# A GRU recurrence on 8 cores: parts of 40 and 24 sequences, the new state's shares issued in parts in even steps

### What does this kernel compute?

```python
# 512 sequences of 200 items, D = 128, 100 classes, everything float32
x = emb[item_seq]; mask = item_seq != 0; h = zeros(512, 128)
for t in range(200):
    mx = x[:, t] @ W + b_i                       # three gates: z, r, candidate
    mh = h @ U + b_r
    z  = sigmoid(mx[:, :D] + mh[:, :D])
    r  = sigmoid(mx[:, D:2*D] + mh[:, D:2*D])
    hh = tanh(mx[:, 2*D:] + r * mh[:, 2*D:])
    h  = where(mask[:, t, None], z * h + (1.0 - z) * hh, h)
out = softmax(h @ Wout + bout)
```

### What was edited?

The two parts become 40 and 24 sequences wide (they were 32 and 32) for the scans, the r sigmoids, tanh, nzc and h. In even steps from step 8 on, the matmuls of the new state's shares for r and for the candidate are issued once for each part, and the first part waits only for the first part of nzc or h; in odd steps they stay whole. The share of z stays whole in all steps. The gathers of tiles 8 and above wait for the second scan of a step, where they waited for zh of that step.

```diff
+FIRST = 40
-        scanned_early = sb("scanned_early", [P, SEQS])
+        scanned_early = sb("scanned_early", [P, 2 * (SEQS - FIRST)])
-        scanned_first = bank[6][:, 0:SEQS]
-        HALF = SEQS // HALVES
-        assert SEQS == HALVES * HALF and HALVES == 2
+        scanned_first = bank[6][:, 0:2 * FIRST]
+        assert HALVES == 2 and 0 < FIRST < SEQS
+        part = [slice(0, FIRST), slice(FIRST, SEQS)]
+        part_pairs = [slice(0, 2 * FIRST), slice(2 * FIRST, 2 * SEQS)]
         def half(tensor, i):
-            return tensor[:, i * HALF:(i + 1) * HALF]
+            return tensor[:, part[i]]
         def pairs(tensor, i):
-            return tensor[:, i * 2 * HALF:(i + 1) * 2 * HALF]
+            return tensor[:, part_pairs[i]]
+        def divided(t):
+            return t >= 2 * GROUP and t % TILE_STEPS == 0
...
                 if q == AT_ONCE:
                     pool.wait_ge(s_r_second, 1)
+                elif q >= GATHERS:
+                    pool.wait_ge(s_pre, HALVES * (gather_after(q) + 1))
                 elif q >= SINGLES:
                     pool.wait_ge(s_shares, SHARES * gather_after(q) + 1)
...
             def new_share(t):
-                pe.wait_ge(s_shares, SHARES * t)
-                by_columns(step_cols(r_bank, t), minus_U[:, :], nzc[:, :], False, True).then_inc(s_reset, 1)
-                pe.wait_ge(s_h, HALVES * t)
-                by_columns(cand_h_step(t), gate(U_sb, 2), h[:, :], False, True).then_inc(s_r_and_share, 1)
+                if divided(t):
+                    pe.wait_ge(s_shares, SHARES * t - 1)
+                    by_columns(half(step_cols(r_bank, t), 0), minus_U[:, :], half(nzc, 0), False, True)
+                    pe.wait_ge(s_shares, SHARES * t)
+                    by_columns(half(step_cols(r_bank, t), 1), minus_U[:, :], half(nzc, 1), False, True
+                               ).then_inc(s_reset, 1)
+                    pe.wait_ge(s_h, HALVES * t - 1)
+                    by_columns(half(cand_h_step(t), 0), gate(U_sb, 2), half(h, 0), False, True)
+                    pe.wait_ge(s_h, HALVES * t)
+                    by_columns(half(cand_h_step(t), 1), gate(U_sb, 2), half(h, 1), False, True
+                               ).then_inc(s_r_and_share, 1)
+                else:
+                    pe.wait_ge(s_shares, SHARES * t)
+                    by_columns(step_cols(r_bank, t), minus_U[:, :], nzc[:, :], False, True).then_inc(s_reset, 1)
+                    pe.wait_ge(s_h, HALVES * t)
+                    by_columns(cand_h_step(t), gate(U_sb, 2), h[:, :], False, True).then_inc(s_r_and_share, 1)
                 by_columns(step_cols(z_bank, t), gate(U_sb, 0), h[:, :], False, True).then_inc(s_update, 1)
```

### Where does the old version spend its time?

One profiled execution on the slowest core, in us unless ns is written; L12 is line 12 of the kernel. 1 busy time (PEld: TensorE's weight loads), 2 busy tenths in 40 slices (PEclk: granted clock), 3 DMA queues, 4 the chain that ended last, 5 costly groups with the idle time before them and its releaser, 6 DMA issues.

```text
span 330.3 us, 10606 instructions; the slowest of 8 cores (327.6 to 330.3 us)
## 1 busy us (share of the span) xinstructions
PE 317.3 (96%) x3738; PEld 210.0 (64%) x3738; DVE 230.0 (70%) x1419; ACT 244.9 (74%) x1207; POOL 95.8 (29%) x110
## 2 busy tenths in 40 slices
PE   7899999999999999999999999999999999999994
PEld 5666666666666666666666666666666666666662
DVE  2567777677767777777767776777767776777774
ACT  4477777777777777777777777777777777777764
POOL 5423323233232232332323323223233232332200
PEclk9999999999999999999999999999999999999998
DMA  3100000000100000000000000000000000000000
GB/s 76 34 26 26 18 27 19 24 28 18 27 21 22 26 19 26 25 18 27 19 26 24 20 26 18 23 28 18 26 22 21 26 18 28 25 18 26 19 2 4
DMA packets 4055, 7.77 MB, mean 24 GB/s; under 512 B 2146, under 2 KB 2402, under 8 KB 4002
## 3 DMA queue, kind: packets, MB, share of 16 engines
q0 software_dynamic: 3200, 6.56, 6.8%
q1 hardware_dynamic: 658, 0.52, 0.8%
q10 hardware_dynamic: 144, 0.00, 0.0%
HBM read 7.05 MB, written 0.03 MB: 21 GB/s over the span
## 4 chain that ended last, share of the span: by engine, by line
PE 82%; DVE 10%; ACT 3%; issue 2%; DMA 2%; ACTq 0%; DVEq 0%
PE bank L313 50%; PE bank L300 27%; DVE bank L499 5%; PE bank L315 3%; ACT gated L433 3%; DVE bank L502 3%; DVE zh L508 2%; DMA x<-emb,row 1%; PE bank L308 1%; DMA items_sb<-items 1%; PE bank L286 0%; PE bank L400 0%; ACT exps L455 0%; DVE nzc L512 0%; PE bank L402 0%
## 5 line engine op out<-in xcount | busy, mean ns | idle before, releaser
L269 POOL DMA_INDIRECT x<-emb,row x100 | 94.5, 945 | 213.1 <-DVE nzc L512 206.9
L499 DVE TENSOR_TENSOR_SCAN bank<-gated,bank 128x64 f32<-128x64 f32 x200 | 59.0, 295 | 93.0 <-ACT gated L433 92.4
L300 PE MATMUL bank<-xT,W_sb 128*128 128x256 f32 x288 | 100.7, 431 | 0.0
L433 ACT ACTIVATE gated<-bank 128x32 f32<-128x32 f32 x200 | 40.1, 201 | 66.2 <-PE bank L315 64.9
L313 PE MATMUL bank<-h,U_sb 128*64 128x64 f32 x796 | 88.6, 234 | 0.0
L315 PE MATMUL bank<-h,U_sb 128*64 128x64 f32 x796 | 88.6, 234 | 0.0
L313 PEld LDWEIGHTS bank<-zh,U_sb 128*64 128x64 f32 x398 | 38.0, 134 | 67.6 <-DVE zh L508 66.8
L512 DVE SCALAR_TENSOR_TENSOR nzc<-z,bank 128x32 f32<-128x32 f32 x398 | 72.9, 189 | 0.0
L439 ACT ACTIVATE bank<-bank 128x32 f32<-128x32 f32 x398 | 71.7, 183 | 0.1
L313 PE MATMUL bank<-zh,U_sb 128*64 128x64 f32 x398 | 65.4, 246 | 6.4 <-DVE zh L508 0.8
L315 PE MATMUL bank<-zh,U_sb 128*64 128x64 f32 x398 | 65.4, 246 | 0.0
(11 more groups left out here) (57 smaller groups left out, 248.6 us busy)
## 6 DMA issues: line engine op xcount, KB each, us to landing
x<-emb,row POOLq DMA_INDIRECT x100, 2.5
W_sb<-W SPq DMA_DIRECT2D x1, 192.0 KB
U_sb<-U SPq DMA_DIRECT2D x1, 192.0 KB
items_sb<-items SPq DMA_DIRECT2D x1, 50.0 KB, 2.4
Wout_sb<-Wout SPq DMA_DIRECT2D x1, 50.0 KB
probs_out<-probs SPq DMA_DIRECT2D x1, 25.0 KB, 1.8
both<-b_both ACTq DMA_DIRECT2D x1, 3.0 KB, 2.2
bout_sb<-bout SPq DMA_DIRECT2D x1, 0.4 KB
```

The costliest lines, as they stand in the source:

```text
L269: pool.indirect_dma_start(x[:, q, :], None, emb, bass.IndirectOffsetOnAxis(row[:, q:q + 1], 0)).then_inc(s_x[q % GATHERS], 16)
L300: return pe.matmul(cols, gate(W_sb, n), xT[g % 2][:, :], start=False, stop=False, skip_group_check=True)
L433: act.activation(half(r, 0), half(step_cols(r_bank, t), 0), ACT.Sigmoid).then_inc(s_r_and_share, 1)
L499: dve.tensor_tensor_scan(scanned(t, 0), pairs(gated, 0), pairs(cand_step(t), 0), 0.0, ALU.mult, ALU.add).then_inc(s_pre, 1)
```

### What were the times without the change?

| what | value |
|---|---|
| median of 3 runs (lowest to highest) | 330.71 us (330.68 to 331.53) |
| profiled execution: its own time | 332.07 us |
| profiled execution: span of the slowest core | 330.3 us (the cores: 327.6 to 330.3) |
| busy share: TensorE matmul, weight load | 96%, 64% |
| busy share: VectorE, ScalarE, GpSimd | 70%, 74%, 29% |
| granted TensorE clock over the span | 0.996 of full speed |
| chain of waits: TensorE, VectorE, ScalarE | 82%, 10%, 3% |

### Did it help?

The edit saved 1.4% of the run time.

| | before | after |
|---|---|---|
| median, us | 331.12 (4 runs) | 327.08 (4 runs, 326.91 to 327.66) |
| ratio, with 95% interval | | 0.9862 (0.982 to 0.9904) |
| spans of the eight cores, profiled run | 327.6 to 330.3 us | 322.9 to 325.1 us |
| executed instructions of TensorE, matmul and weight load each | 3738 | 4506 |
| an undivided step (average) | 1.578 us | 1.570 us |

By the medians the kernel became 1.2% faster, about 4 us; the ratio in the table is not that of the medians and shows 1.4%: one of the four runs before took 334.69 us, where the others took 330.68 to 331.53 us. The ratios leave out runs in a slower state, in which cores of one die had a lower clock (one of the four with the odd steps divided, at 421.14 us). The averages of this text are taken from the starts of the first scan in steps 9 to 187 of core 0, even and odd steps apart.

What follows compares the result with a forecast made beforehand. The prediction took a ring of 1.58 us a step, filled by no engine, as the bound. Divided steps cost 0.045 us less, undivided 0.035 us more: 96 x -0.045 + 104 x 0.035 = -0.7 us, so 330.0 us, range 325.0 to 334.5.

Steps and rivals of the forecast that it cites:

- The ring: Steady part, 1.58 us a step that no engine fills: second nzc, new share, first r sigmoid, first scan, tanh, nzc.
- The charge of 0.035 us a step for the longer first part: First scan grows from 64 to 80 elements, tanh and nzc right behind also grow a little: 0.035 us more each step.
- The saving of 0.08 us in a divided step: Behind the second nzc, 24 columns instead of 64 are left in 96 of 200 steps: pair of passes 0.08 us shorter.
- The candidate's share gains as much from the parts of h: On TensorE in divided steps, the candidate's share was to gain as much, 0.08 us, from the parts of h.
- The earlier gather release is worth nothing: The gathers' earlier release was taken to be off the ring and worth nothing.
- The strongest way to the other side: In divided steps, four more weight loads and passes queue behind the keep share: 0.04 us gained, not 0.08, so 333.8 us.

### Why the time was within the range and the sum behind it was wrong

The kernel went from 331.12 to 327.08 us (ratio 0.9862, 0.982 to 0.9904), and two parts of the change made it faster. Uneven parts alone, with the shares whole in every step, gave 329.55 us against 331.35 us. Dividing the shares in the even steps as well led from there to 327.08 us, 2.5 us less (2.9 us by the averages of the steps). The prediction of 330.0 us expected almost no change, with a range of 325.0 to 334.5 us. That the time was inside this range is luck in part: the range was wide, and two terms missed in opposite directions, a charge that was a gain and a saving that was under half its size.

**The ring.** The prediction said that no engine is full and that the steps turn in a ring from the second nzc over the new share, the first r sigmoid, the first scan, tanh and nzc back. That there is such a ring held: a step took 1.578 us before, and what shortened the ring showed in the step. That tanh and nzc stand on it with their first parts did not hold, as follows.

**The charge of 0.035 us a step for the longer first part.** This step failed, in its sign. It assumed that the first tanh starts right behind the first scan and that the second nzc only waits behind the first. The ring in truth went through the second part: the second tanh waits for the second scan, and the second scan ends after both scans, whose sum (64 + 64 or 80 + 48 elements) stays the same. The trace has it: a first scan of 80 elements took 33 ns longer, 328 for 295 ns, and the first nzc started 0.58 us behind the start of that scan in place of 0.55 us. But the second scan ended 0.48 us behind that start in both kernels, the second tanh began 0.03 us later in both, and it and the second nzc were each 7 to 10 ns shorter with 24 sequences than with 32. So TensorE took up the share 0.95 us behind the scan in place of 0.96 to 0.97 us. The slack lay in the first part, and a smaller second part shortened tanh and nzc at the end of the ring, by 0.016 us. The first r sigmoid does lie on the ring with its first part, and gave half of that back: 208 ns with 40 sequences for 200 ns with 32. With uneven parts and nothing divided a step took 1.570 us, 0.008 us less than before, where 0.035 us more was charged: over 200 steps a gain of 1.7 us in place of a loss of 7 us.

**The saving of 0.08 us in a divided step.** The mechanism was right and the size was not: a divided step took 0.031 us less than an undivided one (1.539 and 1.570 us), 3 us over 96 steps in place of 7.7 us. Two causes are in the trace.

First, of the work behind the second nzc it was the spacing of its two passes that shrank, from 0.11 to 0.06 us, and some of that was given back because the first of them started 0.02 us behind its weight load and not with it. From that weight load to the start of the last pass it took 0.081 us in place of 0.108 us (medians, core 0). What follows the last pass hardly shrank, by 6 ns: the r sigmoid starts 0.27 us behind the start of that pass with 64 columns (152.36 to 152.63 before) and with 24 columns (152.99 to 153.26 after). The Trainium skill, page "TensorE: Matmul & The Clock Gate", section "Single matmul latency", has the time of one warm bf16 matmul as (398 + N) / 2.4 ns, most of it independent of the columns N; by it, as an estimate for these float32 passes, 40 columns fewer are worth 17 ns. The trace agrees that the columns count for little: the last pass is recorded with 0.22 us at 24 and at 64 columns, and the 6 ns by which the sigmoid comes sooner are less than the estimate.

Second, passes of fewer columns came no closer together. From 152.88 us the passes of a divided step follow one another 0.05 to 0.06 us apart, whether with 40 or with 24 columns. The Trainium skill, page "TensorE: Matmul & The Clock Gate", section "LDWEIGHTS (loading the stationary operand)", puts a weight load at P / 1.2 ns by its columns P; for the 64 columns of each load that is 53 ns. The trace agrees in that the loads start 0.05 to 0.06 us apart, though each is recorded with 0.13 to 0.14 us; that the loads set the spacing is not shown. With equal parts and the same division the stretch from the weight load to the last pass was 0.081 us too, with 32 columns in place of 24. So equal parts gained three quarters as much from the division, 0.023 us a step, as unequal ones with 0.031 us.

**The candidate's share gains as much from the parts of h.** This was too high. With only the share for r divided the even steps took 1.549 us, so the candidate's share brings 0.010 of the 0.031 us. The first scan waits for the later of two: the r sigmoid, and the candidate's share. With the candidate's share whole the sigmoid came as early as in the changed kernel, but the candidate's last pass started 0.012 us later and the scan 0.010 us later. Dividing it moved that last pass by no more than this, and in the trace its two passes for the second part of h stand right behind the two for the first part, 0.05 to 0.06 us apart.

**The earlier gather release is worth nothing.** Right: with the old release in the changed kernel it took 327.34 us, a ratio of 0.9857 to the kernel before, where the changed kernel has 0.9862.

**The strongest way to the other side.** It said that more passes queue up behind the share of zh and halve the saving, for 333.8 us. The saving was indeed under half, 0.031 of 0.08 us, but not for this reason in the main: the queue of the first part's passes delayed the first pass of the second part by 0.02 us in the changed kernel, and with equal parts, where that pass was not delayed (0.002 us), the last pass started no sooner behind its weight load. And with the uneven parts a gain and not a charge the time fell all the same.

### What carries over to other kernels?

When work is cut into two parts that are pipelined over two engines, find out which part's chain closes the ring before charging for a longer first part. If the second is last at every stage, moving work from the second part to the first costs nothing there while the first part has slack; how far beyond 40 sequences this goes no run here shows. Splitting a small matmul to start it earlier gained spacing and not latency here: the stretch from its first weight load to its last pass fell from 0.11 to 0.08 us with 32 or with 24 columns, and the 0.27 us from there to its reader stayed. And when a variant is tried, look at every core: with the odd steps divided too, one die was 3 us faster and the other lost some 80 us.

### What did the runs show of the hardware?

With the shares divided in all steps, or in the odd steps alone, the kernel took 408.92 and 411.57 us. Cores 0 to 3 ran as the ring asks (spans of 320.6 and 323.5 us), and cores 4 to 7 took 399 to 411 us. The clock does not explain it: in the profiled run with all steps divided those cores had 0.997 to 0.998 granted, in that with the odd ones 0.975 to 0.998, and the loss was the same. Divided in the even steps alone, it took 327.08 us on as many instructions as with the odd ones, so their number does not explain it either. On core 7 with the odd steps divided, two steps took 1.93 + 2.13 us in place of 1.54 + 1.57 us on core 0. That is 0.95 us for each gather and 86 us over 91 gathers, of the 88 us between the spans of the two cores, and it stopped behind the last gather.

A loss that comes with each gather and ends with the last one points to the gathers. Odd and even steps differ in other work too, such as the projections on TensorE; but the divided odd steps behind the last gather had the same projections and took 1.54 us. With the even steps divided GpSimd's gather ran from 151.64 to 152.59 us and was over before the divided passes began at 152.79 us; with the odd steps divided it began at 200.25 us, among them. On core 0 it began among them as well (199.90 us), and nothing was lost. With the gathers 0.15 us later and the even steps divided, by the old release, they still ended 0.07 us before the divided passes, and nothing was lost either. The passes of the divided share are recorded at their usual spacing, but what waits for them comes up to 1.3 us after the start of the last one. The Trainium skill, page "Perfetto Trace Analysis", section "Summary: the profiler window per engine type", says that TensorE's recorded end is an estimate; that fits here, where a pass recorded with 0.22 us released its reader 1.33 us after its start.

What in the chip holds the results back, why only on one die, and whether moving the gathers by one step would cure it, stays open: it was not tried. That the overlap of gather and divided passes is the cause is argued from these signs and not shown.
